# ScalarE writes the rounded high part of the special experts' features itself; VectorE's cast is dropped

### Which function is being tuned?

```python
h1 = _gelu(jnp.einsum('th,ehf->etf', nx, up_W) + up_b[:, None, :])
s0 = _gelu(_ln(jnp.einsum('etf,efg->etg', h1[i0], spec0_W) + spec0_b[:, None, :], ln0_g[:, None, :], ln0_b[:, None, :]))
t1 = _gelu(jnp.einsum('etf,efg->etg', h1[i1], spec1a_W) + spec1a_b[:, None, :])
s1 = _ln(jnp.einsum('etg,egf->etf', t1, spec1b_W) + spec1b_b[:, None, :], ln1_g[:, None, :], ln1_b[:, None, :])
s2 = _gelu(jnp.einsum('etf,efg->etg', h1[i2], spec2_W) + spec2_b[:, None, :])
h2 = h1.at[i0].set(s0).at[i1].set(s1).at[i2].set(s2)
out_e = jnp.einsum('etf,efh->eth', h2, down_W) + down_b[:, None, :]
```

### Which lines change?

For the up products of experts 0 to 2 of a group and for the A product, ScalarE computes Gelu of each bank twice: first into the tile of rounded type, then into the full one, which alone signals. VectorE keeps the subtraction only, and no longer runs one bank's cast ahead of the other's subtraction.

```diff
         for f in range(self.BANKS.get(kind, 0)):
             act.wait_ge(self.s_up, self.index[(i,) + job + (f,)] + 1)
             src = k.ps[:, f, :]
+            if kind == "U" and e < 3:
+                a(k.hh[:, half, f, :], src, ACT.Gelu, bias=v("up_b", 4 * FC, e * FC + f), scale=1.0)
+            elif kind == "A":
+                a(k.t1h[:, half, f, :], src, ACT.Gelu, bias=v("s1a_b", 2, f), scale=1.0)
             if kind == "U":
                 m = a(k.h[:, half, f, :], src, ACT.Gelu, bias=v("up_b", 4 * FC, e * FC + f), scale=1.0)
...
-        n = self.BANKS[kind]
-        first = self.low[i, kind, e, half] - n
-        for f in range(n + 1):
-            if f < n:
-                dve.wait_ge(self.s_h, self.index[i, kind, e, half, f] + 1)
-                v.tensor_copy(hh[:, half, f, :], h[:, half, f, :]).then_inc(self.s_hi, 1)
-            if f:
-                dve.wait_ge(self.s_hi, first + f)
-                v.tensor_tensor(hl[:, half, f - 1, :], h[:, half, f - 1, :], hh[:, half, f - 1, :].bitcast(F32),
-                                ALU.subtract).then_inc(self.s_lo, 1)
+        for f in range(self.BANKS[kind]):
+            dve.wait_ge(self.s_h, self.index[i, kind, e, half, f] + 1)
+            v.tensor_tensor(hl[:, half, f, :], h[:, half, f, :], hh[:, half, f, :].bitcast(F32), ALU.subtract).then_inc(self.s_lo, 1)
```

More of the change, by code:

```diff
@@ L1864, in __init__ @@
         self.s_r, self.s_rp, self.s_zn = s("z_rstd"), s("z_rstd_steps"), s("z_normed")
-        self.s_hi, self.s_lo, self.s_first = s("h_high"), s("h_low"), s("first_steps")
+        self.s_lo, self.s_first = s("h_low"), s("first_steps")
         heads = (["U00", "Z00", "U01", "U10", "Z01", "U11"], ["U00", "U01", "Z00", "Z01", "U10", "U11"])
```

### What does the profiler show before the change?

The page is one execution under the profiler, slowest core; times in us unless marked ns, Lnnn a source line. Parts: engine busy times, 40 slices in busy tenths (PEclk is TensorE's granted clock), DMA queues, the critical chain, the costliest instruction groups (busy, mean ns, idle before and its releaser), DMA issues.

```text
span 1123.9 us, 16717 instructions
## 1 busy us (share of the span) xinstructions
PE 945.7 (84%) x5726; PEld 713.7 (64%) x5726; DVE 672.9 (60%) x2655; ACT 487.1 (43%) x1191; POOL 240.1 (21%) x247
## 2 busy tenths in 40 slices
PE   3555558999999979888997898889898999987998
PEld 1223225999755648845564554668787888864896
DVE  2988896322566652378577858577814568146434
ACT  2444443534466545565664646323323134232321
POOL 4435452232100011210003000412133010112111
PEclk9566767999999999999999899989999999986999
DMA  7100000223000047640000000001012000001693
GB/s 252 44 1 1 1 1 1 76 76 101 23 1 2 1 130 225 231 167 1 1 1 1 2 1 1 1 1 57 1 57 76 1 19 19 1 28 40 227 337 110
DMA packets 30339, 64.98 MB, mean 58 GB/s; under 512 B 2728, under 2 KB 18992, under 8 KB 29360
## 3 DMA queue, kind: packets, MB, share of 16 engines
q1 hardware_dynamic: 28208, 59.69, 15.6%
q10 hardware_dynamic: 1024, 2.14, 0.5%
q0 software_dynamic: 1024, 2.10, 0.5%
HBM read 58.15 MB, written 5.77 MB: 57 GB/s over the span
## 4 chain that ended last, share of the span: by engine, by line
PE 58%; DVE 19%; ACT 9%; issue 5%; POOL 5%; DMA 3%; SPq 0%; DVEq 0%; ACTq 0%; POOLq 0%
PE ps L875 16%; ACT a_probs L1599 5%; PE ps L935 5%; PE ps L2020 5%; PE ps L1349 3%; PE ps L1190 3%; DVE a_negmax L1650 2%; PE ps L1549 2%; PE ps L1454 2%; PE ps L1565 2%; PE ps L1517 2%; PE ps L1534 2%; PE ps L1471 2%; DVE xhat L217 2%; PE ps L1492 2%
## 5 line engine op out<-in xcount | busy, mean ns | idle before, releaser
L1599 ACT ACTIVATE a_probs<-ps,a_negmax 128x320 f32<-128x320 f32 x192 | 99.1, 523 | 85.3 <-DVE a_negmax L1650 85.3
L1517 PE MATMUL ps<-a_k,a_q 64*128 64x320 f32 x384 | 72.0, 479 | 26.0 <-ACT a_probs L1599 25.9
L1650 DVE TENSOR_REDUCE a_negmax<-ps 128x2 f32<-128x640 f32 x96 | 77.6, 822 | 25.1 <-PE ps L1517 18.2
L2032 ACT ACTIVATE f_h<-ps,vecs_sb 128x512 f32<-128x512 f32 x64 | 44.1, 689 | 88.9 <-PE ps L875 88.7
L1667 DVE TENSOR_SCALAR a_probs<-a_probs,a_sums 128x320 f32<-128x320 f32 x192 | 67.1, 392 | 3.4
L1517 PEld LDWEIGHTS ps<-a_k,a_q 64*128 64x128 f32 x384 | 31.1, 187 | 58.2 <-ACT a_probs L1599 49.6
L1534 PE MATMUL ps<-consts_sb,a_probs 128*128 128x128 f32 x384 | 60.7, 288 | 6.4 <-ACT a_probsT L1607 5.4
L201 POOL TENSOR_SCALAR r<-mv 128x4 f32<-128x4 f32 x16 | 3.2, 200 | 290.7 <-DVE mv L192 290.5
L2137 DVE SCALAR_TENSOR_TENSOR x_res<-ps,r_comb,x_res 128x128 f32<-128x128 f32 x64 | 18.0, 342 | 76.0 <-PE ps L2020 76.0
L1534 PEld LDWEIGHTS ps<-consts_sb,a_probs 128*128 128x128 f32 x384 | 45.1, 147 | 28.7 <-ACT a_probsT L1607 23.0
L1607 ACT ACTIVATE a_probsT<-ps 128x512 f32<-128x512 f32 x96 | 52.0, 601 | 20.6 <-PE ps L1536 20.6
(11 more groups left out here) (310 smaller groups left out, 2337.1 us busy)
## 6 DMA issues: line engine op xcount, KB each, us to landing
wf_sb<-wf_dram SPq DMA_DIRECT2D x24, 512.0 KB, 3.5
ws_sb<-wf_dram SPq DMA_DIRECT2D x16, 768.0 KB, 5.7
ws_sb<-wf_dram SPq DMA_DIRECT2D x22, 514.0 KB, 5.3
ws_sb<-ws_dram SPq DMA_DIRECT2D x4, 1024.0 KB, 6.1
wa_sb<-wf_dram SPq DMA_DIRECT2D x5, 768.0 KB, 4.7
routed_y<-wf_sb SPq DMA_DIRECT2D x8, 256.0 KB, 5.7
ws_sb<-ws_dram SPq DMA_DIRECT2D x4, 512.0 KB, 5.9
routed_x<-f_w_high SPq DMA_DIRECT2D x2, 704.0 KB, 11.7
```

The lines of the kernel that those rows point to most:

```text
L1517: k.nc.tensor.matmul(k.ps[:, m, 0:self.KEYS], k.aq[64 * hh:64 * hh + 64, j, qt * P:(qt + 1) * P], self.keys(hh, j), start=True, stop=True) ...
L1599: k.nc.scalar.activation(k.ap[:, slot, :], k.ps[:, m, 0:self.KEYS], ACT.Exp, bias=k.anm[:, slot:slot + 1], scale=1.0, accum_out=k.asm[:, s ...
L1650: v.tensor_reduce(k.anm[:, slot:slot + 2], k.ps[:, banks, 0:self.KEYS], AX, ALU.max, negate=True).then_inc(self.s_mx, 2)
L2032: m = a(k.h[:, half, f, :], src, ACT.Gelu, bias=v("up_b", 4 * FC, e * FC + f), scale=1.0)
```

### How fast was the old version?

| | |
|---|---|
| time, median of 3 (lowest to highest) | 1128.07 us (1124.14 to 1130.45) |
| the profiled execution: its time, its span | 1126.04 us, 1123.9 us |
| busy over the span: TensorE, VectorE, ScalarE, GpSimd | 945.7, 672.9, 487.1, 240.1 us |
| busy from 713 to 994 us, about the experts of layer 2 (281 us): TensorE, VectorE, ScalarE, GpSimd | 262.53, 161.25, 89.56, 59.47 us |
| mean granted TensorE clock in that stretch | 0.96 of full speed |

### Faster or slower?

Change in run time: +0.6%.

The changed kernel takes 1131.24 us (median of 20 runs, 1126.08 to 1134.72) against 1124.05 us of the kernel before (20 runs, 1118.27 to 1131.02): ratio 1.006, 95% interval 1.0042 to 1.0078. It is slower by some 7 us; 18 were forecast.

What follows compares the result with a forecast made beforehand. TensorE was taken to bound layer 2's experts, busy 262.53 of 281 us. Bank waits 16, expert 1 in the first group 1, late low parts 3, less 2 back: 18 us, or 1146 us, range 1138 to 1155.

Steps and rivals of the forecast that it cites:

- 1.38 us for two Gelus of a bank: Doubled up products back to back ahead of transposes: ScalarE falls behind, product down 5.3 us later, three places, 16 us.
- what VectorE's relief gives back, put at 2 us: Without casts, part of TensorE's 5.28 us wait before the second group's first special product goes: some 2 us back.
- (1 + 3 - 2): Outside the three places: 1 us at the first group's expert 1, 3 us for late low parts, 2 us back.
- a subtraction is held too: Before the second group's first special product a subtraction was also held, 1.75 us, so not all the wait goes.
- The late low parts: Special products closely following their up product: last low part after eight Gelus and a subtraction; two places, 3 us together.
- The 1 us put at expert 1's two up products in the first group: A special product stands between these two up products, so the doubled Gelus cost only about 1 us there.
- The way to the other side: Freed VectorE ends TensorE's waits on low parts and rows, about 8 us: 1120 us; chance of faster 0.04.

### Why was the prediction right in direction and too high?

The forecast was 1146 us, between 1138 and 1155; 1131.24 were measured. Some 4 of the 15 us lie in the base: the 18 us were added to 1128.07 us, the median of 3 runs, where 20 runs have 1124.05. The rest lies in two terms of the sum.

The main cause is the one forecast: TensorE waits for banks 0 to 3. Where the up products of both halves, each with a doubled Gelu, stand back to back ahead of the transposes, ScalarE empties banks more slowly than TensorE fills them, and the product down starts 3.65 us later: three places, 10.96 us. The rest of the stage gives 5.5 us back, and the kernel ends up some 7 us slower. With as many ScalarE operations but the roundings moved behind the transposes, those 10.96 us vanished and the kernel went from 7 us slower than before to some 3 us faster (1120.99 against 1123.63 us). So it is not ScalarE's work in total but where it holds a bank.

**The step that failed first: 1.38 us for two Gelus of a bank.** The forecast took a Gelu's duration, 0.69 us, for the distance from one Gelu to the next, since eight ran 0.68 us apart before. That distance was TensorE's: three matmuls a bank, 0.23 us from start to start. Freed of that pace, ScalarE starts a Gelu every 0.57 us: sixteen took 9.13 us where 11.1 were forecast. Each place therefore cost 3.65 us instead of 5.3, three of them 11 instead of 16. The trace before held a sign of it, in the group view of the activations that empty the transposes' banks (ns least/median/most):

```profile
L2040 ACT ACTIVATE f_h<-ps,vecs_sb x16: 772/792/822, 808.0 to 945.9; 128x512 f32<-128x512 f32 x16
```

Eight of them, 0.79 us each, took 5.46 us together: 0.67 from start to start. Durations on ScalarE overlap, and their product with a count is no time. The Trainium skill's "ScalarE: Activation LUTs", under "What ACT_TABLE_LOAD costs", gives an activation with a pointer for its bias 280 ns + 0.833 ns for each of N elements, and lets neighbours overlap by about 93 ns: at N = 512 an estimate of 0.71 us alone and 0.61 in a row. The trace agrees in kind and overlaps a little more, 0.69 alone and 0.57 in a row.

**The step that failed second: what VectorE's relief gives back, put at 2 us.** With the second Gelu left out and the cast gone the kernel took 1115.96 against 1123.63 us: 7.7 us. In the changed kernel the stage outside the three places is 5.5 us shorter, where the forecast had it 2 us longer (1 + 3 - 2). Three stretches make up nearly all of that, and not all of it is shown to be VectorE's:

- From the second group's first up product to its first special product: 11.08 us before, 9.65 after, and 11.08 again with the two Gelus kept and the cast put back. The cast, with the order that it brings, is shown to be the cause.
- From expert 1's first special product (A10) to expert 2's up product (U20) in the first group: 26.78 to 23.86 us. TensorE's longest wait fell from 2.74 to 1.28 us, and the mean granted clock rose from 0.94 to 1.00, which is the other half.
- From expert 1's second up product (U11) to A10: 17.36 to 16.03 us, with the clock at 1.00 instead of 0.90. With the roundings moved behind the transposes, and no cast either, it took 17.39 at 0.90; so this part is not shown to come from VectorE.

In the first two VectorE's work was held up while GpSimd ran. The second group's first low parts, before:

```profile
861.61 4.61 POOL L1926 TENSOR_TENSOR ws_sb_r<-ws_sb,f_ws_high 128x2048 fp32r<-128x2048 f32 x1
862.13 5.13 DVE L2069 CAST wa_sb_r<-f_h 128x512 fp32r<-128x512 f32 x2 [0.30 <-ACT f_h L2032]
```

and after:

```profile
857.38 9.67 DVE L2070 TENSOR_TENSOR f_h_r<-f_h,wa_sb_r 128x512 fp32r<-128x512 f32 x8 [0.88 <-ACT f_h L2036]
```

Before, two casts of 0.42 us took 5.13 beside GpSimd's subtraction; after, eight subtractions of 0.68 us took 9.67, but no cast stands among them.

The other place, at expert 1's second special product (A11), before, in the timelines of GpSimd, VectorE and TensorE:

```profile
782.23 1.98 POOL L1924 CAST f_ws_high<-ws_sb 128x2048 fp32r<-128x2048 f32 x1 [1.17 <-DMA ws_sb<-ws_dram]
784.29 4.94 POOL L1926 TENSOR_TENSOR ws_sb_r<-ws_sb,f_ws_high 128x2048 fp32r<-128x2048 f32 x1
...
784.68 5.17 DVE L2069 CAST f_t_high<-f_t 128x512 fp32r<-128x512 f32 x2
...
790.97 0.68 DVE L2081 TENSOR_TENSOR f_z<-ps,rows_sb 128x512 f32<-128x512 f32 x1
...
791.70 0.50 PE L875 MATMUL ps<-ws_sb_r,f_t_high 128*128 128x512 f32 x1 [2.74 <-DVE f_z L2081]
```

and after:

```profile
775.40 1.90 POOL L1924 CAST f_ws_high<-ws_sb 128x2048 fp32r<-128x2048 f32 x1 [0.20 <-DMA ws_sb<-ws_dram]
777.38 4.95 POOL L1926 TENSOR_TENSOR ws_sb_r<-ws_sb,f_ws_high 128x2048 fp32r<-128x2048 f32 x1
...
778.65 4.83 DVE L2070 TENSOR_TENSOR f_t_r<-f_t,f_t_high 128x512 fp32r<-128x512 f32 x2 [0.81 <-ACT f_t L2038]
...
783.40 0.68 DVE L2078 TENSOR_TENSOR f_z<-ps,rows_sb 128x512 f32<-128x512 f32 x1
...
784.13 0.50 PE L875 MATMUL ps<-ws_sb_r,f_t_high 128*128 128x512 f32 x1 [1.28 <-DVE f_z L2078]
```

The hold is still there: two subtractions of 0.68 us take 4.83 beside GpSimd's. But before, two subtractions still came behind the casts (1.28 us), and the row that TensorE waits for began 1.74 us after GpSimd's end (789.23 to 790.97); now it begins 1.07 us after it (782.33 to 783.40). These 0.67 us are the lighter VectorE's: in all four kernels without that cast the row began 1.07 or 1.08 us after GpSimd's end.

The other 0.8 us of the shorter wait are GpSimd's own: its subtraction began 8.56 instead of 9.37 us after the start of A10. The cast ahead of it waited for the load of `ws_sb`, which was issued 0.64 us after that start in both traces and landed at 6.53 us instead of 7.25. In the kernel with the Gelu doubled only for a group's first expert and for A, which runs the same code there, the load landed at 7.19 us, the clock was 0.93, and the stretch took 25.97 us, a gain of 0.8 instead of 2.9. So the lighter VectorE alone gives 0.7 us there. Why the load landed at 6.38 to 6.69 us in the three traces without any cast and at 7.16 to 7.25 in the three with some stays open, with one execution of each.

So the forecast was right that a subtraction is held too, and wrong that little would be gained. The Trainium skill's "SBUF — State Buffer", under "Who interferes with whom", says that VectorE and GpSimd contend only for a pair of ports that they share, that this is an exclusive lock, and that a VectorE instruction with two SBUF inputs contends with a GpSimd instruction that reads SBUF. The trace agrees: the first of the two subtractions lasted 4.23 us instead of 0.68 and ended at 782.88, GpSimd's at 782.33.

**The late low parts, put at 1.5 us for each of two places,** came to 0.54 us at the first special product (U00 to Z00 took 6.58 instead of 6.04), again because Gelus start 0.57 us apart; at the second group's the lighter VectorE outweighs them. **The 1 us put at expert 1's two up products in the first group** did not show there (U11 to D00 took 8.96 instead of 9.18 us); banks cost 0.92 us one pair earlier, from U01 to Z01 (6.85 instead of 5.93).

**The way to the other side,** by which the freed VectorE gives about 8 us while the bank waits hide behind the row normalisation that releases the transposes, was half right. With one Gelu only, the lighter VectorE did go with 7.7 us. But the bank waits were not hidden: TensorE's transposes waited up to 0.50 us for each bank, for `f_h` from ScalarE.

### What carries over to other kernels?

Before moving work to an idle engine, look whether that engine frees a buffer that the busiest one waits for: let the buffer go first, and do the added work from a copy later. Here that turned 7 us lost into some 3 gained. Price an engine by the distance between starts in a stretch where nothing else paces it, not by the duration of one instruction. And compare stages, not spans, where the executions vary by more than the effect.

### What did the runs show of the hardware?

Two things were not expected. A Gelu of 128 x 512 from PSUM lasts 0.69 us, yet ScalarE starts one every 0.57 us, and the shown durations grow along a chain of sixteen, from 0.69 to 0.80 us.

TensorE's granted clock differed between traces in the same stretch, from expert 1's second up product (U11) to its first special product (A10). There is one wait of 2.07 us in the kernel before, and in three others: one Gelu only, the Gelu doubled only for a group's first expert and for A, and the roundings moved behind the transposes. In three of these four traces the clock fell to half, 1.2 GHz, for 3.41 us, from 0.2 to 1.2 us after that wait on, and the stretch took 17.36 to 17.39 us at a mean of 0.90; with one Gelu only it stayed at 1.00 (15.72 us). In the changed kernel, and with the two Gelus kept and the cast put back, the wait is cut into three of 0.4 to 0.5 us, and the clock stayed at 1.00 (16.03 and 16.02 us). Whether cutting the wait is what kept the clock up is not shown: it held once beside a wait of 2.07 us, in the kernel whose low parts are all zero, and why stays open. One profile for each kernel is too few to say how much of the 7 us the clock gave back.
